# Six of 32 embedding fields picked by one-hot products of whole tables instead of indirect gathers

## The edit

Fields 26 to 31 are not gathered any more. Their six tables (256 KB each) are loaded whole ahead of W, with the 1000 rows spread over 125 partitions of 8 rows each, in two DMAs for each table. TensorE multiplies the ids, cast to fp32 and broadcast along the free axis, by the identity, which puts the 128 ids of a field on every partition (`spread`). VectorE compares them with the numbers of the rows that a partition holds and so makes eight one-hot matrices (`hot`), in a ring of three. TensorE adds up eight products of a one-hot matrix and a part of the table in PSUM (`found`), and ScalarE copies two fields at a time to `rows`. GpSimd makes the row numbers by one iota and issues 26 gathers, the last 16 with a fill ahead of them; it does not wait for all gathers any more ahead of its folds.

```diff
-PAUSED, PAUSE = 22, 470
+PICKED = 6
+CHUNK, CHUNKS = 8, 125
+SPLIT = 112
+HOT_RING = 3
+PAUSED, PAUSE = 16, 470
+FIRST_PICKED = FIELDS - PICKED
...
+        banks = left[:, :, :, :, :].rearrange("p r h n e -> p (r h) (n e)")
+        spread = [banks[0:CHUNKS, 4, :], banks[0:CHUNKS, 5, :], turned[0:CHUNKS, 0, :, :].rearrange("p n b -> p (n b)")]
+        found = [banks[:, k, 0:2 * DIM] for k in (2, 3, 4)]
...
             sp.dma_start(ids_sb[:, :], ids).then_inc(ids_in, 16)
+            for n in range(PICKED):
+                table = tables[FIELDS - 1 - n].rearrange("(r q) d -> r q d", q=CHUNK)
+                sp.dma_start(whole[0:SPLIT, n, :, :], table[0:SPLIT, :, :]).then_inc(whole_in[n], 16)
+                sp.dma_start(whole[SPLIT:CHUNKS, n, :, :], table[SPLIT:CHUNKS, :, :]).then_inc(whole_in[n], 16)
...
+            nc.gpsimd.iota(numbers[:, :], pattern=[[1, CHUNK]], base=0, channel_multiplier=CHUNK,
+                           allow_small_or_imprecise_dtypes=True).then_inc(numbers_made, 1)
             pool.wait_ge(ids_in, 16)
-            for f in reversed(range(FIELDS)):
+            for f in reversed(range(FIRST_PICKED)):
...
-            for m in range(BLOCKS):
-                pool.wait_ge(fields_in[m], 32)
             for s in FOLDS:
...
-                pe.wait_ge(fields_in[m], 32)
+                if 2 * m >= FIRST_PICKED:
+                    pe.wait_ge(picked, BLOCKS - m)
+                else:
+                    pe.wait_ge(fields_in[m], 32)
...
             pe.wait_ge(ident_made, 1)
+            pe.wait_ge(ids_cast, 1)
+            for n in range(PICKED):
+                nc.tensor.matmul(spread[n // 2][:, ROWS * (n % 2):ROWS * (n % 2) + ROWS],
+                                 ids_f[:, PICKED - 1 - n:PICKED - n].broadcast_to([PART, CHUNKS]), ident[:, :], start=True, stop=True).then_inc(spread_ready, 1)
+            for n in range(PICKED):
+                pe.wait_ge(hot_made, n + 1)
+                pe.wait_ge(whole_in[n], 32)
+                at = DIM * (1 - n % 2)
+                for q in range(CHUNK):
+                    last = nc.tensor.matmul(found[n // 2][:, at:at + DIM], hot[0:CHUNKS, n % HOT_RING, q, :], whole[0:CHUNKS, n, q, :],
+                                            start=(q == 0), stop=(q == CHUNK - 1), skip_group_check=True)
+                last.then_inc(found_ready, 1)
...
+            dve.wait_ge(ids_in, 16)
+            nc.vector.tensor_copy(ids_f[:, :], ids_sb[:, FIRST_PICKED:FIELDS]).then_inc(ids_cast, 1)
+            dve.wait_ge(numbers_made, 1)
+            for n in range(PICKED):
+                dve.wait_ge(spread_ready, n // 2 * 2 + 2)
+                if n >= HOT_RING:
+                    dve.wait_ge(found_ready, n - HOT_RING + 1)
+                nc.vector.tensor_tensor(hot[0:CHUNKS, n % HOT_RING, :, :],
+                                        spread[n // 2][:, ROWS * (n % 2):ROWS * (n % 2) + ROWS].unsqueeze(1).broadcast_to([CHUNKS, CHUNK, ROWS]),
+                                        numbers[0:CHUNKS, :].unsqueeze(2).broadcast_to([CHUNKS, CHUNK, ROWS]),
+                                        ALU.is_equal).then_inc(hot_made, 1)
...
+            for n in range(0, PICKED, 2):
+                f = FIELDS - 2 - n
+                act.wait_ge(found_ready, n + 2)
+                nc.scalar.copy(rows[:, f:f + 2, :].rearrange("p f d -> p (f d)"), found[n // 2]).then_inc(picked, 1)
```

More of the change, by code:

```diff
@@ L162, in sem @@
             return ctx.enter_context(nc.semaphore(name))
+        assert all(tables[f].shape[0] == CHUNK * CHUNKS for f in range(FIRST_PICKED, FIELDS))
         ids_sb = sb("ids_sb", [PART, FIELDS], INT32)
+        ids_f = sb("ids_f", [PART, PICKED])
+        numbers = sb("numbers", [PART, CHUNK])
+        whole = sb("whole", [PART, PICKED, CHUNK, DIM])
+        hot = sb("hot", [PART, HOT_RING, CHUNK, ROWS])
         rows = sb("rows", [PART, FIELDS, DIM])
@@ L191, in build @@
         y_acc = turned[0:1, 1 - y_bank, 0, :]
-        ids_in = sem("ids_in")
-        fields_in = [sem(f"fields_in{m}") for m in range(BLOCKS)]
+        banks = left[:, :, :, :, :].rearrange("p r h n e -> p (r h) (n e)")
+        spread = [banks[0:CHUNKS, 4, :], banks[0:CHUNKS, 5, :], turned[0:CHUNKS, 0, :, :].rearrange("p n b -> p (n b)")]
+        found = [banks[:, k, 0:2 * DIM] for k in (2, 3, 4)]
+        ids_in, ids_cast, numbers_made = sem("ids_in"), sem("ids_cast"), sem("numbers_made")
+        whole_in = [sem(f"whole_in{n}") for n in range(PICKED)]
+        spread_ready, hot_made, found_ready, picked = sem("spread_ready"), sem("hot_made"), sem("found_ready"), sem("picked")
+        fields_in = [sem(f"fields_in{m}") for m in range(FIRST_PICKED // 2)]
         w_in = [sem(f"w_in{n}") for n in range(len(W_LOADS))]
```

## The program it belongs to

```python
e = jnp.stack([tbl_f[ids[:, f]] for f in range(32)], axis=1)   # [1024, 32, 64]
idx_i, idx_j = np.triu_indices(32, k=1)                        # 496 pairs
left = jnp.einsum('bpd,pde->bpe', e[:, idx_i], W)              # W: [496, 64, 64]
z = jnp.sum(left * e[:, idx_j], axis=-1)                       # [1024, 496]
h = jnp.concatenate([z, dense_ctx], axis=1)                    # [1024, 512]
h = jnp.maximum(h @ W_top1 + b_top1, 0.0)
h = jnp.maximum(h @ W_top2 + b_top2, 0.0)
y = h @ W_top3
```

## Baseline

| what | value |
|---|---|
| median of 3 runs | 94.01 us (93.67 to 95.17) |
| the profiled execution: its own time, its span | 94.81 us, 93.0 us |
| PE busy | 61.1 us (66%) |
| DVE busy | 52.3 us (56%) |
| ACT busy | 46.8 us (50%) |
| POOL busy | 68.7 us (74%) |
| DMA | 10.85 MB, 315 GB/s from 12 to 37 us |

### Its profile

How to read it: one execution, slowest core, us unless ns; L and a number is a source line. 1 busy time by engine, 2 the same in 40 slices (tenths; PEclk the granted TensorE clock), 3 DMA queues, 4 the chain that set the end, 5 groups by cost and what they waited for, 6 DMA issues and landing times.

```text
span 93.0 us, 1170 instructions; the slowest of 8 cores (89.3 to 93.0 us)
## 1 busy us (share of the span) xinstructions
PE 61.1 (66%) x252; PEld 30.3 (33%) x252; DVE 52.3 (56%) x77; ACT 46.8 (50%) x347; POOL 68.7 (74%) x98
## 2 busy tenths in 40 slices
PE   0000015386097968399999766998779959897781
PEld 0000002230023512278523222432264244491570
DVE  0000001030607294995299999999997996987011
ACT  0500011130024114396099999999789589781430
POOL 2487778989989898998989007999999999991000
PEclk9999999999999999855559999999995799999999
DMA  0469999999999999401010000000000000000000
GB/s 10 86 186 362 339 286 316 319 332 367 303 294 315 319 302 289 101 18 28 14 33 17 14 0 0 4 4 0 0 0 0 0 0 4 0 7 0 0 0 0
DMA packets 4793, 10.85 MB, mean 117 GB/s; under 512 B 1713, under 2 KB 2354, under 8 KB 4786
## 3 DMA queue, kind: packets, MB, share of 16 engines
q1 hardware_dynamic: 2930, 9.72, 32.2%
q0 software_dynamic: 1024, 1.05, 5.3%
q10 hardware_dynamic: 832, 0.01, 0.5%
HBM read 10.78 MB, written 0.00 MB: 116 GB/s over the span
## 4 chain that ended last, share of the span: by engine, by line
ACT 33%; PE 20%; issue 20%; DMA 9%; another core or an unknown queue 8%; DVE 7%; POOL 1%; DVEq 0%; ACTq 0%
ACT prod L410 28%; PE left L304 9%; DMA rows<-in_tbl,ids_sb 7%; DVE prod L354 5%; PE left L282 4%; ACT x_stat L401 3%; DMA ids_sb<-in_ids 3%; PE left L327 2%; PE turned L262 2%; PE turned L318 2%; DVE z L367 1%; POOL rows L235 1%; ACT zT L397 1%; PE turned L335 1%
## 5 line engine op out<-in xcount | busy, mean ns | idle before, releaser
L354 DVE TENSOR_TENSOR prod<-left,rows 128x1024 f32<-128x1024 f32 (+3 forms) x36 | 37.2, 1040 | 30.1 <-issue 22.7
L304 PE MATMUL left<-w,x_stat 64*128 64x512 f32 (+4 forms) x174 | 45.5, 617 | 7.7 <-issue 3.8
L410 ACT ACTIVATE prod<-prod 128x64 f32<-128x64 f32 x160 | 38.6, 246 | 5.2 <-issue 2.7
L235 POOL DMA_INDIRECT rows<-in_tbl,ids_sb x32 | 30.5, 954 | 8.0 <-issue 6.1
L247 POOL TENSOR_TENSOR prod<-prod 128x384 f32<-128x384 f32 (+5 forms) x38 | 26.4, 716 | 6.6 <-DVE prod L354 5.1
L410 ACT ACTIVATION_READ_ACCUMULATOR prod<-prod 128x1 f32 x160 | 30.4, 190 | 0.0
L304 PEld LDWEIGHTS left<-w,x_stat 64*128 64x128 f32 x174 | 20.4, 234 | 23.9 <-issue 12.4
L262 PE MATMUL turned<-ident,rows 128*128 128x128 f32 x16 | 6.5, 409 | 18.1 <-issue 17.8
L367 DVE TENSOR_REDUCE z<-prod 128x12 f32<-128x192 f32 (+9 forms) x36 | 17.5, 491 | 1.4 <-POOL prod L247 1.4
L401 ACT COPY x_stat<-turned 128x128 f32<-128x128 f32 x16 | 4.1, 258 | 27.5 <-PE turned L262 12.0
L262 PEld LDWEIGHTS turned<-ident,rows 128*128 128x128 f32 x16 | 2.6, 163 | 29.3 <-issue 23.6
(11 more groups left out here) (16 smaller groups left out, 8.1 us busy)
## 6 DMA issues: line engine op xcount, KB each, us to landing
w<-in_W SPq DMA_DIRECT2D x8, 736.0 KB
w<-in_W SPq DMA_DIRECT2D x2, 704.0 KB
w<-in_W_top SPq DMA_DIRECT2D x1, 1024.0 KB
rows<-in_tbl,ids_sb POOLq DMA_INDIRECT x32
w<-in_W_top SPq DMA_DIRECT2D x1, 512.0 KB
w<-in_W SPq DMA_DIRECT2D x1, 448.0 KB
w<-in_W SPq DMA_DIRECT2D x1, 192.0 KB
b<-in_b_top ACTq DMA_DIRECT2D x1, 2.0 KB, 2.2
```

The costliest lines, as they stand in the source:

```text
L235: nc.gpsimd.indirect_dma_start(rows[:, f, :], None, tables[f][:, :], bass.IndirectOffsetOnAxis(ap=ids_sb[:, f:f + 1], axis=0),).then_inc(f ...
L304: last = nc.tensor.matmul(left[:, s % RING, bank, k:k + count, :].rearrange("p n e -> p (n e)"), x, w[at, DIM * place:DIM * (place + count ...
L354: nc.vector.tensor_tensor(out.rearrange("p h n e -> p h (n e)"), factor.rearrange("p h n e -> p h (n e)"), fields.unsqueeze(1).broadcast_t ...
L410: last = nc.scalar.activation(terms, terms, ACT.Copy, accum_out=z[:, col:col + 1])
```

## Forecast, written ahead of the run

VectorE and ScalarE pace the kernel after about 37 us, unchanged; before that, block 15 turns at 18 to 20 us instead of 12.11, but later blocks catch up. Net 3.5 us off: 90.5 us, range 87 to 96 us.

## Timing with the edit

Change in run time: +18.3%.

The changed kernel takes 111.42 us (median of 4 runs, 110.95 to 112.42) against 94.48 us: 1.183 times the time before, 95% interval 1.162 to 1.203. Ratios leave out executions in a slower state, in which the cores of one die take some per cent longer at a lower recorded clock, whatever the kernel. The cores of the changed kernel differ by 16 us, where those of the kernel before lay between 89.3 and 93.0 us. Per core: span and mean granted clock in the changed kernel.

A forecast was written before the change was run, and what follows sets the result against it.

The forecast's parts named there:

- The gain: Blocks 12 to 0, gathered well before needed, follow faster; blocks 10 to 8 finish near 30 to 33 us instead of 37.
- the clock: TensorE's 48 products ahead of block 15: first nine slow, others near 0.2 to 0.245 us, from about 6 us on 12 to 14 us.
- the cost of a product: On TensorE, 0.245 us for each product of two records, after the first layer's products; a slow clock doubles that.
- the strongest way to the other side: TensorE slow through all added products, 21.6 us; block 15 turned at 28 us; time 97.5 us; slower given 0.19.
- the unnamed wait: ScalarE's 4.75 us wait before copying block 11's rows at 25.47 us; such waits may return under a longer stretch of loading.

## Looking back

### Why the prediction was wrong

The prediction was 90.5 us, between 87 and 96 us and more likely faster than not; measured were 111.42 us against 94.48 us.

**The main cause.** The 48 products stand ahead of everything, they ran at the pace of TensorE's low clock (0.43 us each), and on one die GpSimd's gathers, issued at the same time, make TensorE's semaphore increments arrive late. On the slowest core the first block's product moved from 14.88 to 42.55 us, by 27.7 us. On an undisturbed core it came at 27.29 us: 12.4 us of the delay are the products at that pace, 15.3 us the late increments. Holding the gathers back until the products were done made the late increments vanish during the products on all eight cores, in one execution: the first block's product then came at 18.60 to 27.98 us (the kernel took 106.58 us, as it then waited for its gathers). Making one product of eight brought the undisturbed die to 81 us.

**The gain was sized about rightly.** The prediction held that blocks 12 to 0, gathered earlier, would catch up several microseconds: a start 6 to 8 us later and still 3.5 us gained, some 10 to 11 us. Measured, from the first block's product to the end, were 66.9 us instead of 78.1 us on the slowest core, 11.2 us, of which some were late increments of the kernel before; on core 4 of the undisturbed die it was 66.7 instead of 74.9 us, 8.2 us. The late start is not what makes this stretch short: with one product of eight, started at 14.2 to 14.9 us, the undisturbed die took 66.8 us for it.

**First step that failed: the clock.** The prediction let the first nine products run slowly and the others at 0.2 to 0.245 us, 12 to 14 us in all. They took 20.6 us on an undisturbed core, 0.43 us each, the pace of the low clock. Stretches of core 5 of the changed kernel, on the same die (busy time and count of PE, PEld, DVE, ACT and POOL, granted clock, DMA share, GB/s):

```profile
6.00:9.50 3.50, 2.75 (x24) 2.64 (x24) 3.31 (x3) 0.00 (x0) 2.69 (x4) 1.00 1.02 263
9.50:25.00 15.50, 15.50 (x75) 15.50 (x75) 2.45 (x2) 0.53 (x2) 13.42 (x18) 0.50 1.03 326
```

The granted clock fell to 0.50 (1.2 GHz) after TensorE had waited 0.75 us for a table, and it stayed there while TensorE was busy for all of 15.5 us. With W held back until the products were done, the same 80 records took 9.12 us on a core with a granted clock of 1.00 (2.4 GHz), 0.228 us a product and so what the prediction had, and 16.55 us on a neighbour with 0.53. So the cost of a product was right and the clock wrong. The Trainium skill (TensorE: Matmul & The Clock Gate, section "What's actually happening") says that "the default state is throttled, and activity releases the throttle"; this stream was activity without a gap and released nothing, so the measurement goes against reading that sentence as a promise. The same page of the Trainium skill, section "Seeing it yourself", warns that the clock events of a trace can be unreliable. On these three cores the pace of the records, 0.207 us at 0.50 to 0.53 and 0.114 us at 1.00, agrees with them; on cores 4 and 7 of the changed kernel it does not, for their rows show 1.00 beside 0.215 us a record.

The prediction named just this as the strongest way to the other side (48 x 0.45 us, 97.5 us, some 3.5 us more than before). On the undisturbed die it came true: 93.3 to 95.5 us, against 89.3 to 89.9 us before. It had been given too small a chance, and it was not the whole. Where the products ran fast and nothing came late, the change did pay: with the whole change held back by 32 us, three cores with records of 0.115 to 0.122 us took 75.6 to 77.7 us from the first product to the end, which with the products' start at 5.9 us makes 81.5 to 83.6 us (an estimate).

**Second step that failed: the unnamed wait.** In the kernel before, ScalarE copied a block at 25.47 us, 3.1 us after TensorE had turned it, behind a wait that the profile could not name. The prediction put this down to the stretch of loading and expected such waits to come back in number, on the path of a few blocks. It looks like what later cost 15 us, a late increment of TensorE's semaphore on one die; that the two are one thing is argued from this likeness and not shown. The sum had no term for it ahead of the first block, where it cost most. The 15 us are not the loading of W, since they remained with W held back; and loading the 1.5 MB of tables in the kernel before changed nothing (ratio 1.002). Nor do they belong to the first stretch of an execution: with the whole change held back by 32 us they came 32 us later.

**What stays open.** The late increments went away when GpSimd's gathers were held, and in each traced execution of the changed kernel and its variants one die suffers and the other does not. They do not need long or dense products: with bf16 products, 0.6 us for a field instead of 3.4 us, the first block's product still came 20 us later on the worst core than on an undisturbed one. How the gathers hold up TensorE's increments, and why one die only, is not shown. Twenty products added to the old kernel's idle time, beside its gathers, cost only 1.6% (interval 0.5% to 2.8%) in three executions, so it is not a fixed price for each product; in a fourth, without a trace, one core took 104.8 us. Why some cores ran the products at the high clock and others, with the same program, at the low one is open as well. Also open is whether the recording of events takes part, since every execution here was recorded.

### What to carry to other kernels

Work that is put on an idle engine at the very start of a kernel stands ahead of everything if the first block waits for it: price it at the low clock, there, and give that case the larger chance. Read an unnamed wait in the profile before as a cost that may grow with the engine that should have ended it: here a transpose was seen 3 us late before, and 48 products cost 15 us after, most likely by the same delay. Look at the span of every core before reading the page of the slowest one, and compare two cores of the same run: as both run the same program, what differs between them is the clock or the die and not the work.

### What was not expected of the hardware

TensorE's increments came late by 10 us and more on the cores of one die while GpSimd issued gathers: on the slowest core three fields' products were recorded by 16.98 us and the first pair was seen at 26.71 us, by ScalarE and VectorE alike. With the gathers held, the last pair was seen by 27.3 us on all eight cores.

TensorE stayed at the granted clock of 0.50 for 15.5 us in which it was busy throughout. With W held back, one core kept 1.00 through the same stream and ended 8.9 us earlier than its neighbour, which had 0.53 (86.9 against 95.8 us).
